# Idle transposes in the tails of the first batches, five behind each step of two pairs, an earlier layer norm, four residual buffers, and a later end of each part's slots

## The chip, the cores and the metric

The kernel runs on one core of a Trainium2 chip. The metric is the device time of one launch in microseconds (us). PE is TensorE, DVE VectorE, ACT ScalarE, POOL GpSimd, SP SyncE, whose queue (SPq) here only issues DMAs.

## What is computed

One transformer block over 16 batches of 512 tokens, width 256. All data is float32.

```python
h = layernorm(x) * (1 + ca) + sa
x = x + ga * (attention(h) @ w_proj + b_proj)      # 16 heads of 16, rope, causal softmax
h = layernorm(x) * (1 + cb) + sb
combine = route(h)                                  # per token 4 of 16 experts, out of 2 of 4 groups
for e in range(16):
    y_e = silu(h @ w_gate[e].T) * (h @ w_up[e].T) @ w_down[e].T
    out = out + combine[:, e:e + 1] * y_e
x = x + gb * out
```

## The kernel before

Every engine has one program in a fixed order; semaphores join them.

**Attention.** Batch after batch, 16 heads as 8 pairs (p = 0 to 7). A pair has six steps, three per head (`step(h, k)`, lines 735 to 771). A step fills a bank of `ps_t` with scores of pair p (L590) and a bank of `ps_s` with scores of pair p + 2, from which the row maxima are taken (L599, with the mask added in L603). DVE reduces `ps_s` (`row_max`, L1242 and L1245), ACT exponentiates `ps_t` (`exps`, L997), POOL zeroes the masked part (`mask_probs`, L1796 and L1799). `max_rows` (L563) transposes the maxima. In pairs 6 and 7 nothing is filled ahead. After the third step of pair 7 PE transposes the normalised input of the next batch (`h1_transposes`, L727).

**Idle transposes before.** In batches 0 to 3 two transposes of the identity into `ps_m[0]` stand behind each step of pairs 0 to 5 (L739). Nobody reads what they write. Batch 4 and later have none.

**Layer norm of the next batch.** `norm1(b + 1, True)` on DVE takes the moments of `x_in`, at the end of pair 6. POOL raises them to the power -1/2 (`inv_std`, L1808) behind `mask_probs` of head 13. `norm1(b + 1, False)` on DVE, at the start of pair 7, applies them (L1317).

**Tail.** Between the attention of batch b and of b + 1: output projection of b, QKV projection and stacking of b + 1 (`qkv`, `stack`), second layer norm (`norm2`, L1328 and L1333), its transposes (`h2_transposes`, L848), router logits (L855), the first twelve fills of `ps_s` of batch b + 1 (`fill_s`) with their maxima.

**Experts.** Tokens are sorted by expert through DRAM in four parts of four batches. `scatter` on POOL (L1819) writes the rows of a batch during the next batch's attention; `fill_pads` on SP fills each expert's region up with zeros (L455, 16 DMAs, in pair 5 of the next part's first batch). Then 40 duos (two tiles of 128 rows each) per part go through gate, up and down matmuls. A duo's work lies in a slot: `slot_piece(q, 0..3)` on PE puts the pieces of duo q (`a_transposes` L660, `gate_up` L651, `x_transposes` L636, `down` L669) between attention steps or in the tail. `plan()` hands out the slots; `END_PAIR` is the last pair of the next part's first batch that gets one, and where `part_end` stands. Part 3 has no attention beside it: its 40 duos run one after the other at the end, after 12 kept duos of part 2.

**SP.** `slot(q)` stores the result of duo q - 1 (`store_rows`, L440) and then loads the rows of duo q + 3 (`load_rows`, L430), each behind its wait. `load_residual` (L472, L474) loads a 128-token tile of `xc` (two buffers, and waits until the buffer was stored), `store_out` (L479) stores it.

**Combine.** POOL gathers four rows per token (`gather`, L1835), DVE weighs and sums them (`weigh`, L1291 and L1294); `add_stream` on DVE or POOL adds them to `xc`. 20 of the 36 tiles left over at the end are handled between the last 40 duos (`left(s)`, one every second duo), 16 after them.

Of the kernel before, what the change touches and what calls it, by code (L numbers as in the profile page):

```python
# [71 lines left out]
TAIL_PLACES = (4, 7)  # L72
MORE_PLACES = (1, 3, 5, 6)
BEGIN_PLACE = 4
END_PAIR = 6
RANK_PAIR = 1
TABLE_PAIR = 5
TILE_TABLE_PAIR = 3
# [81 lines left out]
def build(nc, x, wqkv, wproj, bproj, rw, rbias, wex, ct, wmod, cosq, sinq, tril_bias, ident, zeros, iota, tile_no, region,  # L160
# [5 lines left out]
    with ExitStack() as ctx:  # L166
        def sb(name, shape, dt=F32):
            return ctx.enter_context(nc.sbuf_tensor(name, shape, dt))
# [7 lines left out]
        def signals(name, per, n=2):  # L176
            return [signal(f"{name}{i}", per) for i in range(n)]
# [69 lines left out]
        aT = sb("aT", [P, 2, 2, P])  # L247
        ye = sb("ye", [P, 2, 2, DIM])
        yg = sb("yg", [P, YG_BUFS, TOP_K, DIM])
        xc = sb("xc", [P, 2, DIM])  # L250
        gate_b = sb("gate_b", [P, 2, DIM])

        stacks = OT[:, :, :].rearrange("p g n -> p (g n)").rearrange("p (s h r) -> p s h r", s=2, r=STRIP)
# [100 lines left out]
        ye_ready = signal("ye_ready", 1)  # L354

        gathered = signals("gathered", 16 * TOP_K, YG_BUFS)
        xc_loaded = signals("xc_loaded", 16)
        out_stored = signals("out_stored", 16)
        gateb_loaded = signals("gateb_loaded", 16)
        summed = signal("summed", TOP_K)  # L360
        gated = signal("gated", 1)
# [25 lines left out]
        def _(sp):  # L387
# [52 lines left out]
                sp.dma_start(dst, ye[:, q % 2, :, :]).then_inc(ye_stored[q % 2].sem, 16)  # L440

            def slot(q):
                if not first_duo(q):
                    store_rows(q - 1)
                if DUO_PART[min(q + 3, ALL_DUOS - 1)] == DUO_PART[q] and q + 3 < ALL_DUOS:
                    load_rows(q + 3)

            def fill_pads(k, experts=range(EXPERTS)):

# [15 lines left out]

            def load_residual(c, t):
                n = combine_no(c, t)
                wait(sp, out_stored[n % 2], n // 2, 0)
                if t == 0:
                    if c >= 2:  # L470
                        sp.wait_ge(gated.sem, combine_no(c - 1, 0))
                    sp.dma_start(gate_b[:, c % 2, :], gate_rows(c, 1, 2).rearrange("p o d -> p (o d)"))\  # L472
                        .then_inc(gateb_loaded[c % 2].sem, 16)
                sp.dma_start(xc[:, n % 2, :], x1_dram[c, t * P:(t + 1) * P, :]).then_inc(xc_loaded[n % 2].sem, 16)  # L474

            def store_out(c, t):
                n = combine_no(c, t)
                sp.wait_ge(out_ready.sem, n + 1)
                sp.dma_start(out[c, t * P:(t + 1) * P, :], xc[:, n % 2, :]).then_inc(out_stored[n % 2].sem, 16)  # L479

            def store_x1(b):
                sp.wait_ge(x1_ready.sem, x1_ready.at(b, 2))
# [60 lines left out]
            store_rows(ALL_DUOS - 1)  # L543
            for s in range(EARLY_TILES, LEFT_TILES + 2):
                left(s)
            for i in range(2):
                sp.wait_ge(out_stored[i].sem, out_stored[i].at(BATCH * TILES // 2, 0))


        @block.tensor  # L550
        def _(pe):
# [17 lines left out]
            def fill_both(b, t_fill, s_fill):  # L569
# [31 lines left out]
                if s_fill is not None:  # L601
                    for lo, hi, n in (((3 * P, SEQ, P),), ((0, 3 * P, 3 * P),), ((2 * P, 3 * P, P),))[k % 3]:
                        ins = mm(s_bank[:, lo:hi], idn_h[:], mask_h[:, 0:n], start=False, stop=True, skip_group_check=True)  # L603
                    ins.then_inc(s_filled.sem, 1)


            def values(b, g, part):

# [122 lines left out]
            def attention(b):  # L731
                for p in range(PAIRS):
                    h0, h1, ahead = 2 * p, 2 * p + 1, p + 2 < PAIRS
                    slots = PAIR_SLOTS.get((b, p), [])
                    def step(h, k):
                        fill_both(b, (h, k), (p + 2, T_FILLS * (h % 2) + k) if ahead else None)
                        if b < PARTS[0] and ahead:
                            for c in range(2):
                                nc.tensor.transpose(ps_m[0][:, c * P:(c + 1) * P], idn[:], idn[:])  # L739

                    step(h0, 0)
                    if slots:
                        slot_piece(slots[0], 0)
                    if p + 1 < PAIRS:
                        max_rows(b, p + 1)
                    step(h0, 1)
                    if slots:
                        slot_piece(slots[0], 1)
                    if len(slots) == 2:
                        slot_b(slots[0])  # L750
                    step(h0, 2)
                    if p and p % 2 == 0:
                        values(b, p // 2 - 1, 0)
                    if p + 1 == PAIRS and b < LAST:
                        pe.wait_ge(s_used.sem, s_used.at(b, PAIRS * S_FILLS))
                        h1_transposes(b + 1)
                    step(h1, 0)
                    if p == RANK_PAIR and b:
                        rank(b - 1)
                    if p and p % 2 == 0:  # L760
                        values(b, p // 2 - 1, 1)
                    if len(slots) == 2:
                        slot_piece(slots[1], 0)
                    elif slots:
                        slot_piece(slots[0], 2)
                    step(h1, 1)
                    if len(slots) == 2:
                        slot_piece(slots[1], 1)
                    elif slots:
                        slot_piece(slots[0], 3)  # L770
                    step(h1, 2)
                    if len(slots) == 2:
                        slot_b(slots[1])
                    if p == TABLE_PAIR and b and PART_OF[b] != PART_OF[b - 1]:
                        pe.wait_ge(ot_ready.sem, ot_ready.at(b, 2))
                        table_rows(PART_OF[b - 1])
                    if p == END_PAIR and PART_OF[b] >= 2 and PART_OF[b] != PART_OF[b - 1]:
                        part_end(PART_OF[b] - 2)
                if b < LAST:
                    qkv(b + 1, 0)  # L780
                values(b, HEADS // OG - 1, 0)
                values(b, HEADS // OG - 1, 1)
# [76 lines left out]
            def tail(b):  # L859
# [35 lines left out]
                if b and PART_OF[b] != PART_OF[b - 1]:  # L895
                    part_begin(PART_OF[b - 1])
                tail_unit(8)
                h2_transposes(b, 0)
                if more:
                    stack(n, 2, 0)  # L900
# [17 lines left out]
                for i in range(4):  # L918
                    if more:
                        fill_s(n, 0, 1 + i)  # L920
                    if late is not None:
                        slot_piece(late, i)
                if more:
                    fill_s(n, 0, 5)
                    fill_s(n, 1, 0)
                    max_rows(n, 0)
                    for k in range(1, S_FILLS - 1):
                        fill_s(n, 1, k)


            pe.wait_ge(consts_in.sem, 176)
# [302 lines left out]
        def _(ve):  # L1234
# [62 lines left out]
            def add_stream(c, t):  # L1297

                n = combine_no(c, t)
                y = yg[:, n % YG_BUFS, TOP_K - 1, :]  # L1300
                ve.wait_ge(summed.sem, summed.at(n + 1, 0))
                if t == 0:
                    ve.wait_ge(gateb_loaded[c % 2].sem, gateb_loaded[c % 2].at(c // 2 + 1, 0))
                tt(y, y, gate_b[:, c % 2, :], ALU.mult).then_inc(gated.sem, 1)
                ve.wait_ge(gated.sem, n + 1)
                ve.wait_ge(xc_loaded[n % 2].sem, xc_loaded[n % 2].at(n // 2 + 1, 0))
                tt(xc[:, n % 2, :], xc[:, n % 2, :], y, ALU.add).then_inc(out_ready.sem, 1)  # L1307

            def norm1(b, first):
                if first:  # L1310
# [38 lines left out]
            def attention(b):  # L1349

                for p in range(PAIRS):
# [18 lines left out]
                    if p + 1 < PAIRS:  # L1370
                        maxima_in(b, p + 1)
                    router_part(0)
                    if ahead:
                        row_max(b, p + 2, 1)
                        row_max(b, p + 2, 2)
# [12 lines left out]
                    router_part(3)  # L1388
                    if p == 2 and b:
                        place_tokens(b - 1)  # L1390
                    if b < LAST and p == 6:
                        norm1(b + 1, True)
                    if first and p == 6:
                        rows_table(PART_OF[b - 1])
                    if b in COMBINE and p >= 6:
# [394 lines left out]
        def _(po):  # L1790
# [48 lines left out]
            def add_stream(c, t):  # L1839

                n = combine_no(c, t)
                y = yg[:, n % YG_BUFS, TOP_K - 1, :]
                po.wait_ge(summed.sem, summed.at(n + 1, 0))
                if t == 0:
                    po.wait_ge(gateb_loaded[c % 2].sem, gateb_loaded[c % 2].at(c // 2 + 1, 0))
                po.tensor_tensor(y, y, gate_b[:, c % 2, :], ALU.mult).then_inc(gated.sem, 1)
                po.wait_ge(gated.sem, n + 1)
                po.wait_ge(xc_loaded[n % 2].sem, xc_loaded[n % 2].at(n // 2 + 1, 0))
                po.tensor_tensor(xc[:, n % 2, :], xc[:, n % 2, :], y, ALU.add).then_inc(out_ready.sem, 1)

            def stack_constants(b):

# [6 lines left out]
            def attention(b):  # L1859
                c = COMBINE.get(b)  # L1860
                for h in range(HEADS):
                    if c is not None and h in GATHERS:
                        for i in GATHERS[h]:
                            gather(c, i // TOP_K, (i % TOP_K,))
                    if b and h in SCATTERS:
                        for i in SCATTERS[h]:
                            scatter(b - 1, i // TOP_K, (i % TOP_K,))
                    mask_probs(b, h)
                    if b < LAST and h == 13:
                        inv_std(b + 1, ln1, rstd1)  # L1870
                if c is not None:
                    add_stream(c, 0)
# [97 lines left out]
```

## Time and profile before

| | |
|---|---|
| median of 3 runs (lowest to highest) | 2405.59 us (2397.28 to 2407.64) |
| the profiled execution | 2402.27 us, its span 2400.5 us |
| mean granted clock of TensorE | 0.897 |
| busy: PE, DVE, ACT, POOL | 85%, 60%, 42%, 37% of the span |

PE is busy for most of the span, but its clock is not always full: a granted clock of 0.5 is 1.2 GHz, 1.0 is 2.4 GHz. The attention of batch b starts with its first exponential (batch 1 at 181.6 us, 2 at 304.6, 3 at 427.7, 4 at 540.3), and its tail ends with the next batch's. The time outside the span is 1.8 us.

### The profile page before, as it was taken

How to read it: one execution, taken by the hardware profiler on the slowest of the kernel's cores; microseconds unless marked ns; L12 is line 12 of the kernel's file. 1: busy time of each engine (PE TensorE's matmuls, PEld its weight loads, DVE VectorE, ACT ScalarE, POOL GpSimd, SP SyncE). 2: the span in 40 equal slices, each digit the busy share in tenths (PEclk: the TensorE clock that was granted, in tenths of full speed). 3: DMA queues.
4: the chain of work that ended last, by engine and by line, in shares of the span. 5: the costliest groups of instructions: out<-in, count | busy, mean ns of one | idle time of the engine just before them, and what ended most of it. 6: DMA issues, size and time to landing. Idle time of an engine off the chain costs nothing. (4 is left out here: it accounts for less than half of the span.)

```text
span 2400.5 us, 38111 instructions
## 1 busy us (share of the span) xinstructions
PE 2050.5 (85%) x11440; PEld 1292.2 (54%) x11440; DVE 1432.2 (60%) x3610; ACT 996.6 (42%) x2037; POOL 876.9 (37%) x1234
## 2 busy tenths in 40 slices
PE   6989797988898999999998989898999998778830
PEld 3455555454556656565656555655556565555620
DVE  3656564657565656575766666676766665334444
ACT  3433333434355344444454545444444444334310
POOL 1214132414132141414262626353444535334446
PEclk9877878887899899999999999999898989899975
DMA  5010101112031212223232424143423233467654
GB/s 195 1 36 34 38 29 42 36 36 69 25 114 49 88 63 84 76 71 114 81 122 80 132 63 140 51 135 93 123 73 117 89 97 100 148 179 211 198 155 142
DMA packets 172243, 223.91 MB, mean 93 GB/s; under 512 B 21872, under 2 KB 151552, under 8 KB 170512
## 3 DMA queue, kind: packets, MB, share of 16 engines
q1 hardware_dynamic: 147472, 154.33, 20.7%
q0 software_dynamic: 24576, 67.14, 9.0%
q8 instruction: 102, 1.67, 0.3%
q14 instruction: 93, 0.76, 0.1%
HBM read 129.03 MB, written 100.75 MB: 96 GB/s over the span
## 5 line engine op out<-in xcount | busy, mean ns | idle before, releaser
L997 ACT ACTIVATE probs<-ps_t 128x512 f32<-128x512 f32 (+1 forms) x768 | 399.4, 525 | 523.0 <-PE ps_t L590 517.3
L1245 DVE TENSOR_REDUCE mmax<-ps_s 128x1 f32<-128x512 f32 (+1 forms) x512 | 318.2, 621 | 195.1 <-PE ps_s L603 187.0
L1796 POOL TENSOR_SCALAR_AFFINE_SELECT probs<-probs 128x384 f32<-128x384 f32 x256 | 135.8, 530 | 802.0 <-ACT probs L997 800.5
L599 PE MATMUL ps_s<-KT,QT 64*128 64x256 f32 (+2 forms) x1024 | 411.4, 444 | 14.4 <-ACT KT L987 11.2
L590 PE MATMUL ps_t<-QT,KT 64*128 64x256 f32 (+2 forms) x1024 | 378.6, 418 | 20.3 <-ACT probs L997 8.8
L651 PE MATMUL ps_m<-w_exp,hT 128*128 x1280 | 353.0, 408 | 17.8 <-issue 14.0
L1835 POOL DMA_INDIRECT yg<-sorted_y,row_y x256 | 248.9, 972 | 186.5 <-DVE xc L1307 65.0
L1819 POOL DMA_INDIRECT sorted_x<-h_tok,place_u x256 | 250.2, 977 | 104.5 <-issue 67.1
L590 PEld LDWEIGHTS ps_t<-QT,KT 64*128 64x128 f32 x1024 | 179.0, 197 | 199.7 <-issue 143.9
L651 PEld LDWEIGHTS ps_m<-w_exp,hT 128*128 128x128 f32 x1280 | 231.4, 199 | 74.7 <-issue 51.8
L599 PEld LDWEIGHTS ps_s<-KT,QT 64*128 64x128 f32 x1024 | 190.3, 207 | 57.0 <-ACT KT L987 16.1
L1242 DVE TENSOR_REDUCE mmax<-ps_s 128x2 f32<-128x512 f32 x256 | 176.7, 690 | 72.4 <-PE ps_s L603 67.0
L603 PE MATMUL ps_s<-mask_h,idn_h 128*128 128x128 bf16 (+1 forms) x768 | 219.0, 285 | 0.0
L1804 POOL TENSOR_TENSOR work<-work 128x512 f32<-128x512 f32 x64 | 87.1, 1361 | 321.3 <-DVE work L1421 321.3
L810 PE MATMUL ps_t<-idn,OT 128*128 128x128 f32 x1024 | 152.8, 299 | 30.5 <-ACT QT L987 13.6
L669 PE MATMUL ps_y<-w_exp,aT 128*128 x640 | 169.5, 388 | 2.4 <-ACT aT L987 2.4
L603 PEld LDWEIGHTS ps_s<-mask_h,idn_h 128*128 128x128 bf16 x768 | 74.8, 97 | 177.1 <-issue 172.7
L624 PE MATMUL ps_o<-probs,V 128*17 128x512 f32 (+3 forms) x2048 | 164.6, 446 | 1.9 <-POOL probs L1799 1.9
L1276 DVE SCALAR_TENSOR_TENSOR gt<-gt,ps_m 128x256 f32<-128x256 f32 x160 | 66.4, 415 | 154.0 <-ACT gt L1011 147.4
L810 PEld LDWEIGHTS ps_t<-idn,OT 128*128 128x128 f32 x1024 | 125.9, 153 | 52.8 <-issue 32.9
L1011 ACT ACTIVATE gt<-ps_m 128x256 f32<-128x256 f32 x160 | 61.3, 383 | 193.0 <-PE ps_m L651 193.0
L791 PE MATMUL ps_s<-w_qkv,probs 128*128 128x512 f32 x256 | 134.7, 653 | 3.8 <-ACT probs L1092 1.7
(177 smaller groups left out, 3033.7 us busy)
## 6 DMA issues: line engine op xcount, KB each, us to landing
xs<-sorted_x SPq DMA_DIRECT2D x320, 128.0 KB
sorted_y<-ye SPq DMA_DIRECT2D x160, 256.0 KB
x_in<-x SPq DMA_DIRECT2D x16, 512.0 KB, 4.5
x<-x SPq DMA_DIRECT2D x16, 512.0 KB, 3.9
x_dram<-x SPq DMA_DIRECT2D x16, 512.0 KB, 5.2
sorted_x<-zeros SPq DMA_DIRECT2D x64, 128.0 KB
xc<-x_dram SPq DMA_DIRECT2D x64, 128.0 KB
y<-xc SPq DMA_DIRECT2D x64, 128.0 KB, 2.1
```

Source lines behind the costliest of these rows:

```text
L590: t_last = mm(t_bank[:, at:at + SEQ - q0], KT[t_rows, t_pair, kt * P:(kt + 1) * P], QT[t_rows, t_pair, q0:SEQ], start=True, stop=True)
L599: mm(s_bank[:, at:at + n], QT[s_rows, p, qt * P:(qt + 1) * P], keys, start=True, stop=False, skip_group_check=True)
L603: ins = mm(s_bank[:, lo:hi], idn_h[:], mask_h[:, 0:n], start=False, stop=True, skip_group_check=True)
L624: ins = mm(ps_o[r0:r0 + HD + 1, kt * P:SEQ], V[:, kt, h, :], probs[:, h % PROB_BUFS, KT_AT[kt]:KT_AT[kt] + n], start=kt == 0, stop=kt == T ...
L651: ins = mm(ps_m[q % 2][:, j * GATE_UP:(j + 1) * GATE_UP], hT[:, q % 2, KC * j + c, :], w_exp[:, bass.ds(offsets[q, j] + c * GATE_UP, GATE_ ...
L669: ins = mm(ps_y[:, j * DIM:(j + 1) * DIM], aT[:, q % 2, j, :], w_exp[:, bass.ds(offsets[q, j] + KC * GATE_UP, DIM)], start=True, stop=True)
L810: ins = nc.tensor.transpose(bank[:, j * P:(j + 1) * P], src[:, 2 * p:2 * p + 2, :].rearrange("p h r -> p (h r)"), idn[:])
L997: nc.scalar.activation(probs[:, h % PROB_BUFS, at:at + n], ps_t[:, f % 2, 0:n], ACT.Exp, scale=SCALE)\
L1242: ins = nc.vector.tensor_reduce(mmax[:, h, 0:2], ps_s[:, f % 2, :].rearrange("p (t n) -> p t n", t=2), AX_X, ALU.max)
L1245: ins = nc.vector.tensor_reduce(mmax[:, h, qt:qt + 1], ps_s[:, f % 2, 0:(qt + 1) * P], AX_X, ALU.max)
L1819: po.indirect_dma_start(out=sorted_x[k % 2][:, :], out_offset=bass.IndirectOffsetOnAxis(ap=place_u[:, t, j:j + 1], axis=0), in_=h2_tok[:, ...
L1835: po.indirect_dma_start(out=yg[:, n % YG_BUFS, j, :], out_offset=None, in_=sorted_y[k % 2][:, :], in_offset=bass.IndirectOffsetOnAxis(ap=r ...
```

## The change

There are six edits.

1. `idle(count)` issues that many idle transposes, now over four column blocks of `ps_m[0]`. In batches 0 to 3: 16 ahead of `h2_transposes(b, 0)` in the tail, 6 behind each of four fills, 2 behind each of the last five fills. In the attention: two behind each step of pairs 0 to 5 in batches 0 to 4, but five in pairs 0 and 1 of batches 1 to 4.
2. `norm1(b + 1, True)` moves from the end of pair 6 to behind `maxima_in` of pair 6, and `inv_std` from head 13 to head 12.
3. `END_PAIR` is 7: one duo of parts 0 and 1 each moves from a tail (batches 5 and 9) to pair 7 of batches 8 and 12, `part_end` with it.
4. `slot(q)` on SP loads first and stores then.
5. `xc` has four buffers in place of two, with their semaphores.
6. `store_rows` of a part's last duo moves with `END_PAIR`.

```diff
-END_PAIR = 6
+END_PAIR = 7
+XC_BUFS = 4
@@ sync
             def slot(q):
+                if DUO_PART[min(q + 3, ALL_DUOS - 1)] == DUO_PART[q] and q + 3 < ALL_DUOS:
+                    load_rows(q + 3)
                 if not first_duo(q):
                     store_rows(q - 1)
-                if DUO_PART[min(q + 3, ALL_DUOS - 1)] == DUO_PART[q] and q + 3 < ALL_DUOS:
-                    load_rows(q + 3)
@@ load_residual (store_out, add_stream and the last waits likewise)
-                wait(sp, out_stored[n % 2], n // 2, 0)
+                wait(sp, out_stored[n % XC_BUFS], n // XC_BUFS, 0)
@@ tensor
+            def idle(count):
+                for c in range(count):
+                    nc.tensor.transpose(ps_m[0][:, (c % 4) * P:(c % 4 + 1) * P], idn[:], idn[:])
@@ attention, step
-                        if b < PARTS[0] and ahead:
-                            for c in range(2):
-                                nc.tensor.transpose(ps_m[0][:, c * P:(c + 1) * P], idn[:], idn[:])
+                        if b <= PARTS[0] and ahead:
+                            idle(5 if b and p < 2 else 2)
@@ tail
                 tail_unit(8)
+                if b < PARTS[0]:
+                    idle(16)
                 h2_transposes(b, 0)
...
                     if late is not None:
                         slot_piece(late, i)
+                    elif b < PARTS[0]:
+                        idle(6)
...
                     for k in range(1, S_FILLS - 1):
                         fill_s(n, 1, k)
+                        if b < PARTS[0]:
+                            idle(2)
@@ vector, attention
                     router_part(0)
+                    if b < LAST and p == 6:
+                        norm1(b + 1, True)
...
                     if p == 2 and b:
                         place_tokens(b - 1)
-                    if b < LAST and p == 6:
-                        norm1(b + 1, True)
@@ gpsimd, attention
-                    if b < LAST and h == 13:
+                    if b < LAST and h == 12:
                         inv_std(b + 1, ln1, rstd1)
```

## Rows read from the trace of the kernel before

**Rows 1.** The page's slices: TensorE's granted clock in tenths, 60 us each.

```profile
PEclk9877878887899899999999999999898989899975
```

**Rows 2.** Busy time by stretch; the figure after the POOL entry is the granted clock.

```profile
181.60:304.60 123.00, 107.62 (x587) 63.70 (x587) 71.47 (x178) 44.91 (x87) 36.38 (x57) 0.79 0.10 35
...
427.70:540.30 112.60, 96.97 (x588) 57.06 (x587) 70.27 (x179) 44.72 (x88) 36.16 (x57) 0.89 0.11 38
181.60:202.70 21.10, 21.10 (x88) 12.64 (x88) 12.46 (x30) 6.39 (x13) 3.25 (x8) 0.50 0.00 1
427.70:442.20 14.50, 13.98 (x88) 8.62 (x88) 11.48 (x27) 6.31 (x12) 2.75 (x7) 0.88 0.00 1
427.70:465.10 37.40, 35.87 (x265) 19.81 (x264) 27.14 (x58) 16.75 (x32) 14.98 (x27) 0.95 0.08 29
540.30:585.40 45.10, 41.02 (x205) 19.64 (x205) 30.86 (x77) 16.57 (x33) 15.44 (x28) 0.66 0.17 50
158.30:161.60 3.30, 3.30 (x19) 3.30 (x16) 0.33 (x1) 2.54 (x6) 1.26 (x1) 0.50 0.42 133
161.80:165.00 3.20, 2.35 (x21) 2.07 (x20) 2.14 (x10) 1.86 (x5) 0.00 (x0) 1.00 0.00 0
124.10:181.60 57.50, 48.88 (x228) 31.14 (x228) 33.41 (x95) 17.98 (x37) 7.84 (x10) 0.80 0.10 33
486.00:540.30 54.30, 45.22 (x227) 28.10 (x226) 33.20 (x95) 17.48 (x37) 7.84 (x10) 0.88 0.10 34
```

**Rows 3.** Line 739, all idle transposes; then two of them in batches 1 and 3.

```profile
L739 PE MATMUL ps_m<-idn x288: 272/277/423, 65.2 to 470.6; 128*128 128x128 f32 x144
...
186.77 0.64 PE L739 MATMUL ps_m<-idn 128*128 128x128 f32 x2
...
437.84 0.39 PE L739 MATMUL ps_m<-idn 128*128 128x128 f32 x2
```

**Rows 4.** Line 727's waits from 60 us on; timelines in batches 2, 4 and 12.

```profile
  DVE x_in L1317: 30.1, 15
...
360.98 0.29 POOL L1799 TENSOR_SCALAR_AFFINE_SELECT probs<-probs 128x128 f32<-128x128 f32 x1
...
364.43 1.04 POOL L1808 TENSOR_TENSOR rstd<-vare,half 128x4 f32<-128x4 f32 x1
...
367.23 1.09 PE L727 MATMUL ps_s<-idn,x_in 128*128 128x128 f32 x4 [4.08 <-DVE x_in L1317]
...
603.81 0.44 PE L727 MATMUL ps_s<-idn,x_in 128*128 128x128 f32 x1 [5.35 <-DVE x_in L1317]
...
1637.42 0.45 PE L727 MATMUL ps_s<-idn,x_in 128*128 128x128 f32 x1 [4.29 <-DVE x_in L1317]
```

**Rows 5.** Timeline, tail of batch 1: wait for norm2; first exponential of batch 2.

```profile
281.43 0.90 PE L848 MATMUL ps_o<-idn,h_tok 128*128 128x128 f32 x3 [3.14 <-DVE h_tok L1333]
...
304.64 0.60 ACT L997 ACTIVATE probs<-ps_t 128x512 f32<-128x512 f32 x1 [13.06 <-PE ps_t L590]
```

**Rows 6.** The last 40 duos: PE's waits (us, times, longest), then timelines.

```profile
PE ps_m L636 <- DMA xs<-sorted_x: 13.6, 15, 2.6
...
2149.45 1.05 SPq L479 DMA_DIRECT2D y<-xc  x1
...
2158.29 0.44 SPq L479 DMA_DIRECT2D y<-xc  x1
2161.04 0.33 SPq L474 DMA_DIRECT2D xc<-x_dram  x1
...
2133.40 0.44 PE L660 MATMUL ps_m<-idn,gt 128*128 128x128 f32 x2
...
2150.02 0.44 PE L660 MATMUL ps_m<-idn,gt 128*128 128x128 f32 x2
```

**Rows 7.** SP's queue in batch 8: the fills and what follows them.

```profile
1110.13 20.58 SPq L455 DMA_DIRECT2D sorted_x<-zeros  x16
1130.76 1.09 SPq L440 DMA_DIRECT2D sorted_y<-ye  x2
```

More of the change, by code:

```diff
@@ L249, in build @@
         yg = sb("yg", [P, YG_BUFS, TOP_K, DIM])
-        xc = sb("xc", [P, 2, DIM])
+        xc = sb("xc", [P, XC_BUFS, DIM])
         gate_b = sb("gate_b", [P, 2, DIM])
@@ L356, in build @@
         gathered = signals("gathered", 16 * TOP_K, YG_BUFS)
-        xc_loaded = signals("xc_loaded", 16)
-        out_stored = signals("out_stored", 16)
+        xc_loaded = signals("xc_loaded", 16, XC_BUFS)
+        out_stored = signals("out_stored", 16, XC_BUFS)
         gateb_loaded = signals("gateb_loaded", 16)
@@ L473, in load_residual @@
                         .then_inc(gateb_loaded[c % 2].sem, 16)
-                sp.dma_start(xc[:, n % 2, :], x1_dram[c, t * P:(t + 1) * P, :]).then_inc(xc_loaded[n % 2].sem, 16)
+                sp.dma_start(xc[:, n % XC_BUFS, :], x1_dram[c, t * P:(t + 1) * P, :]).then_inc(xc_loaded[n % XC_BUFS].sem, 16)
             def store_out(c, t):
@@ L478, in store_out @@
                 sp.wait_ge(out_ready.sem, n + 1)
-                sp.dma_start(out[c, t * P:(t + 1) * P, :], xc[:, n % 2, :]).then_inc(out_stored[n % 2].sem, 16)
+                sp.dma_start(out[c, t * P:(t + 1) * P, :], xc[:, n % XC_BUFS, :]).then_inc(out_stored[n % XC_BUFS].sem, 16)
             def store_x1(b):
@@ L545, in _ @@
                 left(s)
-            for i in range(2):
-                sp.wait_ge(out_stored[i].sem, out_stored[i].at(BATCH * TILES // 2, 0))
+            for i in range(XC_BUFS):
+                sp.wait_ge(out_stored[i].sem, out_stored[i].at(BATCH * TILES // XC_BUFS, 0))
         @block.tensor
@@ L1305, in add_stream @@
                 ve.wait_ge(gated.sem, n + 1)
-                ve.wait_ge(xc_loaded[n % 2].sem, xc_loaded[n % 2].at(n // 2 + 1, 0))
-                tt(xc[:, n % 2, :], xc[:, n % 2, :], y, ALU.add).then_inc(out_ready.sem, 1)
+                ve.wait_ge(xc_loaded[n % XC_BUFS].sem, xc_loaded[n % XC_BUFS].at(n // XC_BUFS + 1, 0))
+                tt(xc[:, n % XC_BUFS, :], xc[:, n % XC_BUFS, :], y, ALU.add).then_inc(out_ready.sem, 1)
             def norm1(b, first):
@@ L1847, in add_stream @@
                 po.wait_ge(gated.sem, n + 1)
-                po.wait_ge(xc_loaded[n % 2].sem, xc_loaded[n % 2].at(n // 2 + 1, 0))
-                po.tensor_tensor(xc[:, n % 2, :], xc[:, n % 2, :], y, ALU.add).then_inc(out_ready.sem, 1)
+                po.wait_ge(xc_loaded[n % XC_BUFS].sem, xc_loaded[n % XC_BUFS].at(n // XC_BUFS + 1, 0))
+                po.tensor_tensor(xc[:, n % XC_BUFS, :], xc[:, n % XC_BUFS, :], y, ALU.add).then_inc(out_ready.sem, 1)
             def stack_constants(b):
```

## The prediction

> **What bounds the kernel now.** I read the page's slices first. TensorE's clock is lowest in the first quarter of the run, batches 0 to 4, where no expert work stands between the attention steps, and otherwise dips once per batch [rows 1]. Then I cut the first batches into stretches [rows 2]. The reader is to see that batch 1 takes 123.0 us at a mean clock of 0.79 and batch 3, with the same instructions, 112.6 us at 0.89 (batch 2, by the starts in the table of times, 123.1). The difference is the clock: pairs 0 and 1 of batch 1 take 21.1 us wholly at 1.2 GHz, those of batch 3 take 14.5 us at 0.88 [rows 2]. The kernel is bound by PE's instruction order there, and cold it is slower than DVE and ACT could go.
>
> Two further waits stand on PE's own path. Ahead of line 727 PE waits 30.1 us in 15 batches for the normalised input, 4.08 in batch 2, 5.35 in batch 4 [rows 4]. In the last 40 duos PE waits 13.6 us for rows of `sorted_x` [rows 6], and the launch can't end earlier than those duos allow: the last 16 tiles are gathered only behind the last store.
>
> **Part A, the earlier layer norm.** In batch 2 the -1/2 power starts at 364.43, though POOL was done with the masks of head 12 at 360.98 + 0.29 = 361.27 [rows 4]; between them stood two scatters and the masks of head 13. The moments move to where DVE waited for nothing in pair 6, so they are there in time. The power thus comes 3.2 us earlier, and of the 4.08 us some 0.9 stays. Where the wait is shorter it goes altogether. In batch 4 (5.35) DVE's `rows_table` is in between, and I leave 0.5; in batch 12 (4.29) DVE is itself late with weighing, and moving the moments out of that queue buys about half, so 2.1 stays; batch 8 keeps 0.4, since its PE is full. That is 30.1 - 0.9 - 0.5 - 2.1 - 0.4 = 26 us. Bounds: 0, if ACT or PE's next piece takes over the wait, and 30.1. What could be late behind it: POOL issues the last scatters 1 us later, which only the next batch reads; `gate` of pair 6's slot sits behind the moments, and its result is wanted in the next pair. I take **24 us**.
>
> **Part B, the idle transposes.** One costs PE 0.64 - 0.42 = 0.21 us at 1.2 GHz and 0.39 - 0.28 = 0.11 us at 2.4 GHz [rows 3]. The question is whether they hold the clock. For it: batches 1 to 3 with two behind each step stay at full clock once they reached it, and pairs 0 to 4 of batch 3 ran at 0.95, while batch 4 without them has 0.66 in the same pairs [rows 2]. Also, from 158.3 to 161.6 us PE did little but transposes, cold, and from 161.8 the clock was 1.0 [rows 2]. Against it: the same two per step did not bring pairs 0 and 1 of batch 1 to full clock in 21 us [rows 2]. Five per step are more than twice that, and the tail ahead of them, where the fills wait for DVE, is now filled up too.
>
> The Trainium skill speaks against this part: "TensorE: Matmul & The Clock Gate", Part 4 (PE-mode transpose), says that full clock doesn't engage for transposes, as they don't count as busy in the same way. By that rule the part would be pure cost (first rival below); the two stretches around 161 us don't agree with it.
>
> The gain at full clock: batches 1 and 2 come to batch 3's length, 10.4 + 10.5 = 20.9 us; the tail of batch 0 to that of batch 3, 57.5 - 54.3 = 3.2 us [rows 2]. The fills at the tail's end, cold today, keep ACT waiting 13.06 us [rows 5]; DVE's twelve maxima and its ranking fill most of that, so I take 1.2 us for each of four tails, 4.8 us (bounds 0 and 2 each). Batch 4's pairs 0 to 4 take 45.1 us against 37.4 in batch 3 [rows 2]; a part of the 7.7 is the expert table that DVE computes there, so I take 4.0 (bounds 0 and 7.7).
>
> The cost: 3 more behind 12 steps are 36 x 0.11 = 4.0 us per batch, in four batches. PE has some slack in these steps at full clock, where DVE and ACT set the pace; I take 1.3 per batch, 5.2 us in all (bounds 0 and 16). The 16 ahead of line 848 take 1.8 us and lie inside a wait of 3.14 us for DVE [rows 5]; without that cover they would cost 1.8 in each of four tails. The six behind a fill take 0.66 us, about what DVE needs for its maximum plus ranking. Sum: 20.9 + 3.2 + 4.8 + 4.0 - 5.2 = 27.7 us. The clock's ups and downs fall differently in each execution, and one of the four tails may still go cold (3.7 us): I take **24 us**.
>
> **Part C, SP's queue in the last 40 duos.** Between 2149.45 and 2158.29, so in 8.84 us, SP serves two duos and one residual tile; from 2158.29 + 0.44 to 2161.04, 2.31 us, it stands still, because the load of `xc` waits for the store just issued to the same buffer [rows 6]. Undisturbed, PE needs (2150.02 - 2133.40) / 4 = 4.16 us per duo, 8.31 for two [rows 6]. With four buffers SP has 8.84 - 2.31 = 6.5 us of work in those 8.31 and is no longer the bound. Loading ahead of storing brings the rows still earlier; the store is then behind it by the issue of two loads, and its buffer is wanted only two duos on. The gain is 20 x (8.84 - 8.31) = 10.6 us by the period and at most 13.6 by PE's waits; I take **12 us** (bounds 0 and 13.6). The 12 kept duos, where SP issues fills all the time, gain nothing. Behind the last duo POOL's 64 gathers stay as they are.
>
> **Part D, the moved slots.** A slot leaves the tails of batches 5 and 9 and comes into pair 7 of 8 and 12, with `part_end`: the same instructions at nearly the same price. New is an order: SP's 16 fills run for 20.6 us from 1110.13, and the stores queued behind them go out at 1130.76 [rows 7]. With pair 7 in use, the store of duo 37 stands behind the fills, and ACT's last `y_out` waits for its landing, to about 1133. ACT would be there a few us earlier; but what it does next waits for PE's QKV and value matmuls, which cover it. I take a loss of **2 us** for both batches (bounds: gain 3, loss 8).
>
> **The sum.** 24 + 24 + 12 - 2 = 58 us off the profiled execution's 2402.3, so 2344. The median of the runs shown lies 3.3 us above that execution, and the clock's luck should be the same: **2347 us**.
>
> **Rivals.**
> - *Transposes do nothing for the clock.* For it: batch 1's cold 21 us with two per step [rows 2]. Then pairs 0 and 1 of batches 1 and 2 pay 36 x 0.21 = 7.6 us each, batch 3 pays 4, batch 4 108 x 0.21 = 23, and four tails 34 x 0.21 = 7 less some 3 of slack: 15 + 4 + 23 + 16 = 58 us lost in place of 24 won. With A, C and D that is 2402.3 + 58 - 34 + 3.3 = 2430 us, slower. It decides from the point where B loses more than the 34 us of the others. Chance 0.06.
> - *The tails still go cold, only the attention warms sooner.* DVE paces the fills, and PE's share there may stay too low. Then pairs 0 and 1 rise after some 4 us, batches 1 and 2 gain 4 us each, batch 4 gains 3, batch 3 loses 1: B is 10, the time 2361. Chance 0.22.
> - *PE's wait ahead of line 727 moves on.* ACT must copy both transposes before PE's QKV, and pair 7 has little else. If half of A comes back there, 2359. Chance 0.14.
> - *The last duos are bound otherwise*, by the gathers' DMA traffic beside them or by DVE. C is nothing, the time 2359. Chance 0.13.
> - *The stores behind the fills hold ACT* (part D at its worst, 8 us): 2353, or worse if the tail's start is late with it. Chance 0.05.
>
> The forecast itself has 0.40. Its own range is 2335 to 2358. The range that holds 8 in 10 goes from 2328, where A and B come whole, to 2378, where two of the rivals meet. About 0.5% (12 us) is what a measurement of this kernel can tell from no change. Faster by more than that 0.92, within it 0.03, slower 0.05.
>
> **What the profile after would show.** A: POOL's power right behind head 12's masks, and line 727 waiting under 6 us in all. B: batches 1 to 3 at about 112 us each or less, a clock of 0.9 or more in them, pairs 0 and 1 near 15 to 16 us at full clock. C: no gap in SP's queue between a store of `out` and a load of `xc`, a duo every 4.2 us, and under 3 us of waiting for `sorted_x`. D: in batch 8, ACT's last `ye` copy of the part no later than PE's value matmuls. What would make me wrong: clocks of 0.5 through pairs 0 and 1 in spite of five idle transposes, or PE's waits turning up at the next line.

## The result and the profile after

The changed kernel takes 2377.5 us (median of 6 runs, 2372.2 to 2382.2), the kernel before, run beside it, 2399.8 (6 runs). The ratio is 0.9903, interval 0.9878 to 0.9928: faster by 23 us (17 to 29). I had forecast 58 us. Runs over 1.5% above the fastest of their kernel are left out of every ratio as slow; in the table below this matters for one kernel, the whole without the attention's part of B, where two of twelve runs (2391 and 2396 us) are left out and the ratio would be some 0.002 higher with them. The profiled execution has a span of 2372.7 us, before 2400.5, and a mean granted clock of 0.916, before 0.897.

The page's slices after, the granted clock in tenths; they answer to [rows 1]:

```profile
PEclk9889899999998999999997999899898989999965
```

The first quarter is warmer, as forecast. Now the stretches of the changed kernel that answer to [rows 2] (from, to and length in us, busy time of each engine, granted clock behind POOL's entry): batches 1 and 3, their pairs 0 and 1, those of batch 2, pairs 0 to 4 of batch 4, and the tails of batches 0 and 3.

```profile
180.30:292.30 112.00, 100.80 (x674) 63.98 (x675) 71.57 (x180) 44.96 (x88) 36.52 (x57) 0.96 0.11 39
405.70:517.30 111.60, 100.56 (x674) 63.10 (x674) 70.90 (x180) 44.67 (x88) 36.41 (x57) 0.96 0.11 39
180.30:196.50 16.20, 16.09 (x124) 11.67 (x125) 12.34 (x29) 6.32 (x12) 3.13 (x8) 1.00 0.00 1
405.70:421.90 16.20, 16.09 (x125) 11.69 (x124) 12.37 (x30) 6.38 (x13) 3.22 (x8) 1.00 0.01 2
292.30:310.50 18.20, 18.09 (x124) 13.14 (x124) 12.16 (x27) 6.30 (x13) 3.15 (x8) 0.88 0.00 1
517.30:559.50 42.20, 40.44 (x302) 24.53 (x302) 30.73 (x76) 16.77 (x33) 15.29 (x27) 0.94 0.14 46
123.90:180.30 56.40, 49.16 (x278) 33.06 (x279) 33.36 (x94) 17.77 (x36) 7.85 (x10) 0.92 0.10 36
461.30:517.30 56.00, 48.62 (x278) 32.46 (x279) 33.52 (x95) 17.56 (x37) 7.86 (x10) 0.93 0.11 37
```

The reader is to see several things. Batch 1 went from 123.0 to 112.0 us, which looks like the forecast. But pairs 0 and 1 of batch 3 went from 14.5 us at a clock of 0.88 to 16.2 us at 1.00 [rows 2]: a higher clock and a longer time, with PE busy for 16.09 of the 16.20 us. Batch 2 did not start warm: its pairs 0 and 1 take 18.2 us at 0.88, and its pair 0 alone 9.6 us at 0.77. And the tails have 0.92 and 0.93 in place of 0.80 and 0.88, yet take 56.4 and 56.0 us in place of 57.5 and 54.3. Pairs 0 to 4 of batch 4 came down from 45.1 to 42.2 us, at 0.94 in place of 0.66.

Part A's place, PE's wait for the normalised input from 60 us on (us, times, longest), against 30.1 us in 15 batches [rows 4], then batches 2 (POOL's masks of head 12 and its power), 4 and 12 in the timeline; what an entry waited for stands in brackets:

```profile
PE ps_s L733 <- DVE x_in L1328: 6.4, 3, 2.9
...
344.30 0.53 POOL L1807 TENSOR_SCALAR_AFFINE_SELECT probs<-probs 128x384 f32<-128x384 f32 x1
345.04 1.04 POOL L1819 TENSOR_TENSOR rstd<-vare,half 128x4 f32<-128x4 f32 x1
...
347.67 1.69 PE L733 MATMUL ps_s<-idn,x_in 128*128 128x128 f32 x8 [0.77 <-DVE x_in L1328]
...
576.00 1.94 PE L733 MATMUL ps_s<-idn,x_in 128*128 128x128 f32 x8 [2.79 <-DVE x_in L1328]
...
1614.07 1.75 PE L733 MATMUL ps_s<-idn,x_in 128*128 128x128 f32 x8 [2.86 <-DVE x_in L1328]
```

Part C's place, SP's queue and PE's `a_transposes` in the last 40 duos, against [rows 6]:

```profile
2137.63 0.47 SPq L480 DMA_DIRECT2D y<-xc  x1
2138.14 0.46 SPq L475 DMA_DIRECT2D xc<-x_dram  x1
```

```profile
2131.75 0.44 PE L666 MATMUL ps_m<-idn,gt 128*128 128x128 f32 x2
...
2152.50 0.44 PE L666 MATMUL ps_m<-idn,gt 128*128 128x128 f32 x2
```

The load of `xc` stands right behind the store of `out`, where before there were 2.31 us. The two PE entries are five duos apart, 4.15 us each. From 2094 to 2279 us PE waits for nothing but its own sequencer ahead of line 642; the 13.6 us of waiting for `sorted_x` are gone. From the `a_transposes` of the first of the 40 duos to those of the last PE takes 162.8 us (2110.8 to 2273.6), before 174.1 (2129.3 to 2303.4).

Part D's place, ACT in batch 8, and PE's value matmuls there:

```profile
1101.06 0.60 ACT L998 ACTIVATE ye<-ps_y 128x512 f32<-128x512 f32 x1 [7.71 <-DMA sorted_y<-ye]
1102.03 0.39 ACT L998 ACTIVATE V<-ps_s 128x256 f32<-128x256 f32 x1
```

```profile
1096.16 1.03 PE L799 MATMUL ps_s<-w_qkv,probs 128*128 128x256 f32 x4
```

ACT's last `ye` copy waits 7.71 us for the store behind the 16 fills, and the values, done on PE at 1097.19, are copied at 1102.03 only.

### The profile page after: what moved, and what is told of

Read it like the earlier page. It is cut to its first block and busy times, and to the rows that moved or that the text cites. A ratio compares the mean times of both kernels' runs of the same rounds, so it can differ in the third digit from the quotient of the medians.

```text
span 2372.7 us, 38944 instructions
## 1 busy us (share of the span) xinstructions
PE 2059.4 (87%) x11856; PEld 1313.5 (55%) x11856; DVE 1433.4 (60%) x3610; ACT 996.7 (42%) x2037; POOL 879.7 (37%) x1234
## 3 DMA queue, kind: packets, MB, share of 16 engines
q1 hardware_dynamic: 147472, 154.33, 21.1%
## 5 line engine op out<-in xcount | busy, mean ns | idle before, releaser
L600 PE MATMUL ps_s<-KT,QT 64*128 64x256 f32 (+2 forms) x1024 | 401.2, 433 | 12.6 <-ACT KT L998 11.2
L591 PE MATMUL ps_t<-QT,KT 64*128 64x256 f32 (+2 forms) x1024 | 365.3, 405 | 17.4 <-ACT probs L1008 7.1
L591 PEld LDWEIGHTS ps_t<-QT,KT 64*128 64x128 f32 x1024 | 172.2, 190 | 191.3 <-issue 143.1
L815 PE MATMUL ps_t<-idn,OT 128*128 128x128 f32 x1024 | 147.5, 291 | 32.9 <-ACT QT L998 15.5
L815 PEld LDWEIGHTS ps_t<-idn,OT 128*128 128x128 f32 x1024 | 120.5, 149 | 55.4 <-issue 34.9
L796 PE MATMUL ps_s<-w_qkv,probs 128*128 128x512 f32 x256 | 129.5, 631 | 4.0 <-ACT probs L1103 2.2
```

The lines of the kernel that those rows point to most:

```text
L591: t_last = mm(t_bank[:, at:at + SEQ - q0], KT[t_rows, t_pair, kt * P:(kt + 1) * P], QT[t_rows, t_pair, q0:SEQ], start=True, stop=True)
L600: mm(s_bank[:, at:at + n], QT[s_rows, p, qt * P:(qt + 1) * P], keys, start=True, stop=False, skip_group_check=True)
L815: ins = nc.tensor.transpose(bank[:, j * P:(j + 1) * P], src[:, 2 * p:2 * p + 2, :].rearrange("p h r -> p (h r)"), idn[:])
```

## The experiments

All kernels below the first row were timed in five rounds beside the kernel before, with 6 or 12 runs each; the us against it are the ratio's distance from 1 times some 2396 us, the median of the kernel before, with the interval. "Late tails" are those of batches 4 to 14. "b1-3" is the length of batches 1 to 3 together in the profiled execution, by the first exponentials.

| kernel | ratio (interval) | us against before | b1-3 |
|---|---|---|---|
| the whole change | 0.9903 (0.9878 to 0.9928) | -23 (-29 to -17) | 337.0 |
| A alone | 0.9900 (0.9875 to 0.9926) | -24 (-30 to -18) | 337.5 |
| B alone | 1.0039 (1.0020 to 1.0057) | +9 (+5 to +14) | 362.0 |
| C alone | 0.9983 (0.9957 to 1.0008) | -4 (-10 to +2) | 355.0 |
| D alone | 0.9976 (0.9954 to 0.9999) | -6 (-11 to 0) | 351.8 |
| A, C, D | 0.9885 (0.9852 to 0.9918) | -28 (-35 to -20) | 337.7 |
| B's tails alone | 1.0042 (1.0013 to 1.0070) | +10 (+3 to +17) | 355.8 |
| B's attention alone | 1.0028 (1.0002 to 1.0054) | +7 (0 to +13) | 352.5 |
| A, C, D, five in pairs 0 and 1 | 0.9911 (0.9882 to 0.9940) | -21 (-28 to -14) | 345.5 |
| whole without the attention's part of B | 0.9863 (0.9836 to 0.9890) | -33 (-39 to -26) | 334.2 |
| A in batches 0 to 3 alone | 0.9939 (0.9908 to 0.9971) | -15 (-22 to -7) | 337.5 |
| A, C, D, late tails' idles | 0.9794 (0.9760 to 0.9828) | -49 (-58 to -41) | 337.7 |
| the same and two in batch 4 | 0.9794 (0.9764 to 0.9823) | -49 (-57 to -42) | 337.7 |
| the same, idles in all tails | 0.9788 (0.9751 to 0.9825) | -51 (-60 to -42) | 340.9 |
| late tails' idles, D undone | 0.9828 (0.9792 to 0.9863) | -41 (-50 to -33) | 337.7 |
| the whole change and late tails' idles | 0.9779 (0.9739 to 0.9819) | -53 (-62 to -43) | 348.1 |

**The parts one by one.** A alone:

```diff
-                    if b < LAST and h == 13:
+                    if b < LAST and h == 12:
```

and the call of `norm1(b + 1, True)` at its new place.

> Part A alone: layer norm of the next batch one head earlier on POOL and at the top of pair 6 on DVE, everything else as before. The forecast on record: 24 us less, so about 2376 us against 2400, spread over all 15 batches by their waits. The theory formed from the two traces (T2): the wait goes nearly everywhere, so pair 7 of batches 1 to 4 is 3 to 4 us shorter and that of later batches 1 us, but in batches 5 to 14 the lengths do not follow, because TensorE's clock falls in the second half of their tails; in all 12 to 16 us, about 2386. Rival (the wait moves on into the next pair or the tail at once, also in batches 1 to 4): under 6 us.

It gave 24 us, the size on record. B alone (all `idle` calls of the change, nothing else):

> Part B alone: all added idle transposes. The forecast on record: 24 us less, about 2376 us, with batches 1 and 2 each 10 us shorter and the four tails some 2 us each. T2: pairs 0 and 1 of batches 1 and 2 bring some 4 us each and batch 4 about 4, the tails 0 to 1 each, batch 3 loses 1 to 3: 14 to 18 us, about 2384. Rival of the record (transposes do nothing for the clock): 58 us more.

It cost 9 us: no theory had that. In the 29 runs of the kernel before beside it the time falls by 17 us per 0.01 of mean clock (correlation -0.94); B's 12 runs have 0.0125 more clock than these (0.9136 against 0.9011) and are 11 us longer in the mean. Pair 0 of batch 1, before and then with B alone, shows how that can be:

```profile
181.60:191.20 9.60, 9.60 (x40) 5.21 (x40) 6.35 (x14) 3.20 (x7) 1.71 (x4) 0.50 0.00 0
```

```profile
187.50:197.10 9.60, 9.60 (x58) 6.78 (x59) 6.13 (x12) 3.21 (x7) 1.65 (x4) 0.77 0.01 2
```

The five raise the clock from 0.50 to 0.77, and the 18 more matmuls on PE use up all that this gives: 9.60 us both times. C alone (the `slot` order and `XC_BUFS = 4`) and D alone:

```diff
-END_PAIR = 6
+END_PAIR = 7
```

> Part C alone: four buffers for the residual rows, the load of rows ahead of the store in SP's list. The forecast on record: 12 us less, all in the last 40 duos, about 2388 us. T2: 9 us, as the last phase of the changed kernel was 9.0 us shorter than before, about 2391. Rival (the last duos are bound by the gathers' traffic or by DVE, and the 9 us came from how the phase before them ended): under 3 us.

> Part D alone: the slot of pair 7 is used in the last batches of the parts (8 and 12), so batches 5 and 9 have one slot less in the tail. The forecast on record: 2 us more (gain 3, loss 8 as bounds), about 2402 us. T2: batches 8 and 12 are 2 to 5 us longer, batches 5 and 9 2 us shorter, sum 3 us more. Rival (the store behind the 16 fills holds ACT and the tail's start): 8 us more, visible as a start of the experts' piece in batch 8 that is over 3 us late.

C alone is two edits, the load ahead of the store and the four buffers; no run parts them. The last phase, from batch 15's first exponential, takes 441.8 us with C alone. Over all profiles of this study it takes 437.8 to 441.8 in the ten kernels with C (mean 440.1) and 447.7 to 454.3 in the seven without (mean 451.2): 11 us, while the median of C alone shows 4 with an interval that ends at 10. D alone gained 6 us (0 to 11), against the forecast and the theory formed from the two traces. The four parts alone add up to -25 us, the whole gave -23. The tails of batches 5 and 9, before (first two lines) and with D alone (last two), show where:

```profile
735.50:799.70 64.20, 58.30 (x281) 39.07 (x280) 35.68 (x100) 22.98 (x48) 7.84 (x10) 0.82 0.16 48
1255.70:1312.80 57.10, 50.59 (x282) 34.79 (x281) 36.04 (x103) 22.88 (x49) 17.13 (x21) 0.96 0.23 69
```

```profile
730.90:785.90 55.00, 47.76 (x262) 32.46 (x261) 34.77 (x99) 21.38 (x44) 7.87 (x10) 0.96 0.13 38
1249.70:1304.70 55.00, 47.75 (x263) 32.47 (x263) 35.32 (x101) 21.36 (x44) 17.05 (x21) 0.96 0.20 59
```

Each tail lost 2.1 us of slot, and batch 5's also its stretch at 1.2 GHz, 27 us long. Pair 7 of batches 8 and 12 took 2.7 and 3.1 us more. But the missing cold stretch can't be put down to D: in the kernel with A, C and D the tail of batch 5 has one of 27 us again and takes 62.1 us. Without the idles in the late tails, that tail takes 57.2 to 64.3 us in seven profiles without D, and 55.0 to 62.1 in five with it.

**The whole without B**, and the two halves of B alone. First A, C and D together:

> The changed kernel without part B: A, C and D together, the idle transposes as before. Alone the parts gave -24 (A), +9 (B), -4 (C) and -6 us (D), which add up to what the whole change gave. If they add up here too (theory: parts are independent, B is the one step that failed), this kernel is 33 us under before, about 2363 us, and some 10 us under the changed kernel. Rival (B pays only with A, as batches 1 and 2 of the two traces suggest, and lost alone by an unlucky clock): this kernel is slower than the changed one, 2385 us or more.

```diff
+                if b < PARTS[0]:
+                    idle(16)
                 h2_transposes(b, 0)
...
+                    elif b < PARTS[0]:
+                        idle(6)
...
                         fill_s(n, 1, k)
+                        if b < PARTS[0]:
+                            idle(2)
```

> Before with only the tail's share of part B: 16 idle transposes ahead of the h2 transposes and 6 or 2 behind the fills, in batches 0 to 3. The record: 8 us less less a little cost, and the next pairs 0 and 1 warm. Theory now: they warm the next pair 0 but cost what they take in the tail, +3 to +8 us. Rival (the tails are where part B paid): -8 us.

```diff
-                        if b < PARTS[0] and ahead:
...
+                        if b <= PARTS[0] and ahead:
+                            idle(5 if b and p < 2 else 2)
```

> Before with only the attention's share of part B: five idle transposes behind each step of pairs 0 and 1 in batches 1 to 4 and two in the other pairs of batch 4. The record: most of B's gain, about 16 us less. Theory now: batches 1 and 2 gain where they were cold, but at full clock pairs 0 and 1 take 7.5 + 8.7 us with five against some 7.3 + 7.1 with two, which takes back 1.8 us in each batch; batch 4 gains 3 to 4: 0 to +6 us in the sum. Rival (the attention is fine and the tail's 16 and 6 alone cost the 9 us): -6 us or better.

A, C and D gave 28 us, the whole with B 23; the 4 us between them are within the intervals. Both halves of B cost alone, the tail's 10, the attention's 7 (0 to 13, so only just told from nothing). Stretches of the kernel with A, C and D: batches 1 and 3, and pairs 0 and 1 of batch 1.

```profile
171.90:284.50 112.60, 99.09 (x587) 58.86 (x588) 70.68 (x178) 44.91 (x87) 36.62 (x57) 0.88 0.11 38
...
397.10:509.60 112.50, 100.16 (x589) 59.81 (x587) 70.21 (x179) 45.23 (x87) 36.46 (x57) 0.86 0.11 38
171.90:186.40 14.50, 13.99 (x87) 8.60 (x88) 11.47 (x27) 6.32 (x12) 2.77 (x7) 0.87 0.00 1
```

This is the reading that decides. Without any of B's transposes, batches 1 and 3 take 112.6 and 112.5 us: the length of batch 3 before, to which B was to bring them. So it is in every profile with A and without B (six kernels, 18 batches, 337.5 to 337.7 us for each three).

**Five against two on top of A.**

```diff
                         if b < PARTS[0] and ahead:
-                            idle(2)
+                            idle(5 if b and p < 2 else 2)
```

> A, C and D as in the kernel without B, plus five idle transposes in place of two behind each step of pairs 0 and 1 in batches 1 to 3, and nothing else of B. The record: pairs 0 and 1 warm, batches 1 to 3 shorter. Theory now: part A alone already brings these batches to 112.5 us with 7.4 + 7.1 us in the two pairs, the first partly cold, and five transposes make them about 7.5 + 8.7 us (or 9.2 + 8.7 where pair 0 starts cold): +1.7 to +3.5 us in each, 5 to 10 us slower than the kernel without B, about 2372. Rival (a warmer tail repays them): no slower than it.

The other way round, the whole change with its attention as before:

> The changed kernel with the five idle transposes taken out (two in batches 0 to 3 as before, none in batch 4), its tail idles kept. Theory (each half of B costs a little on top of A): batches 1 to 3 have 7.1 us in pair 1 in place of 8.7, about 3 to 5 us less than the changed kernel, batch 4 2 us more. Rival (the five hold the clock that the tails' idles have raised): batches 1 to 3 fall back to cold pairs, 6 us or more above it.

Five cost 6 us in the first comparison (medians 2374.4 and 2365.0, ratios 0.0026 apart with 0.0044 of uncertainty, from the two intervals by squares) and 10 in the second (0.0040 with 0.0037). With the 7 alone that is a cost each time, but each is close to the edge of its uncertainty, and two of the three hardly pass it: the times alone barely tell it. The profiles do. Pairs 0 and 1 of batches 1 and 3 without the five, in the second kernel:

```profile
177.20:190.40 13.20, 12.55 (x88) 7.67 (x88) 11.52 (x28) 6.30 (x12) 2.81 (x7) 1.00 0.00 1
402.60:415.80 13.20, 12.54 (x88) 7.66 (x88) 11.52 (x28) 6.29 (x12) 2.83 (x7) 1.00 0.00 1
```

At full clock two per step make 13.2 us, five 16.2. The half cold 14.5 of the kernel with A, C and D lie below the warm 16.2: from such a start no clock repays five. It could from the wholly cold 21.1 us of batch 1 before [rows 2], but those are gone with A, and pair 0 is mostly not warm with five either. In the profiles of the five kernels with five per step, pair 1 stands at 1.00 in all 19 batches, pair 0 in 4 of them; in the other 15 it has 0.76 to 0.84 and takes 8.9 to 9.7 us.

**A in the first batches alone**

```diff
-                    if b < LAST and h == 12:
+                    if b < LAST and h == (12 if b < PARTS[0] else 13):
```

and `norm1` likewise.

> Part A in batches 0 to 3 alone. In every profile with part A and without B batches 1 to 3 take 337.6 us together, in the three without A and B 351.7 to 358.8. Theory: A's gain lies there, direct in pair 7 (3 to 4 us a batch) and through the clock of the next pairs 0 and 1 (the rest), while the later batches' 1 us each is lost in their cold tails: 18 to 22 us less, about 2375. Rival (A's gain is the sum of its waits over all 15 batches, as the record has it): batches 0 to 3 hold 12 of the 24 us by that sum, about 2383.

15 us with an interval of 7 to 22: both numbers lie in it. At least a good part of A's 24 us is made in four batches of fifteen; how much the later ones bring stays open. In the profiled executions batches 5 to 11 take 900.7 us with A early, 901.6 with A everywhere and 900.9 before, though pair 7 is 0.5 to 1.2 us shorter in each with A everywhere.

**Idle transposes where the clock still falls.** In the late tails it falls 37 to 41 us behind the attention's last exponential in nearly every batch, for a few us or for 27. `idle_in(bank, count)` issues idle transposes into a bank that is free at that point.

```diff
+                if more and b >= PARTS[0]:
+                    idle_in(ps_s[:, 0, :], 8)
                 if more:
                     pe.wait_ge(stack_ready.sem, stack_ready.at(n, 4 * TILES))
...
+                    elif more and b >= PARTS[0]:
+                        idle_in(ps_t[:, 0, :], 2)
...
+                        if b >= PARTS[0]:
+                            idle_in(ps_t[:, 0, :], 2)
```

> A, C and D without B, and idle transposes in the tails of batches 4 to 14 instead: 8 into the free score bank ahead of the wait for the stacked rows, 2 behind each of the first fills where no expert slot stands between them and 2 behind each later one, into the free bank of the transposed scores. In these tails TensorE's clock falls at +37 to +39 us and again at +52 to +57 in nearly every batch of every trace, for 3.4 to 27.3 us. If idle transposes keep it up, 1 to 3 us a batch, 12 to 30 us less than the kernel without B. Rival (as in the early tails, they cost what they take: the stretches are paced by the fills' own chain): 5 to 15 us more.

It gave 21 us over A, C and D (2343.7 against 2365.0; ratios 0.0091 apart with 0.0047). Tail of batch 10, the 13 us around the fall of its clock, and the following pair 0, without them:

```profile
1341.80:1403.90 62.10, 55.29 (x263) 36.16 (x263) 35.37 (x100) 21.36 (x44) 17.06 (x21) 0.81 0.21 62
1379.00:1392.00 13.00, 11.55 (x39) 7.49 (x39) 7.36 (x36) 3.05 (x6) 1.09 (x1) 0.56 0.14 45
1403.90:1413.00 9.10, 8.89 (x44) 5.87 (x43) 5.70 (x14) 4.68 (x10) 2.56 (x4) 0.79 0.43 133
```

and with them:

```profile
1334.40:1389.90 55.50, 49.40 (x282) 34.31 (x281) 35.09 (x100) 21.44 (x45) 17.06 (x21) 0.97 0.22 67
1371.50:1384.50 13.00, 12.10 (x58) 8.60 (x58) 9.76 (x44) 4.35 (x8) 1.09 (x1) 0.87 0.21 63
1389.90:1397.80 7.90, 7.67 (x46) 4.90 (x46) 6.24 (x15) 4.77 (x11) 2.94 (x4) 1.00 0.53 176
```

Pair 0 is 7.8 or 7.9 us in batches 5 to 12 where it was 9.0 to 9.6, and no tail of 62 us is left. Batches 5 to 11 take 877.4 us in place of 901.1.

Four variants of it: two transposes behind each step of batch 4 (`b <= PARTS[0]`), that and the same idles in the tails of batches 0 to 3, `END_PAIR` back at 6, and the late idles added to the whole change.

> The kernel with idle transposes in the late tails (A, C, D, no B), plus one piece of B: two idle transposes behind each step in batch 4. Theory: batch 4, which had 1.2 GHz in pairs 0 and 1 and parts of 2 and 4 (7.5 + 9.6 + 10.4 + 7.8 + 9.8 us), gets 1 to 4 us shorter, about 2341. Rival (they cost what they warm): no change.

> The same, with the late tails' idle transposes in the tails of batches 0 to 3 too (8 ahead of the wait for the stacked rows, 2 behind each fill, in place of B's 16 ahead of the h2 transposes and 6 behind a fill). Theory: tails 0 to 3 are cold at a clock of 0.79 to 0.83 from +35 us or so in the kernel without B, and with work of the right amount there they and the next pair 0 get 1 to 4 us shorter each: 5 to 15 us less than the kernel before it. Rival (early tails have too few matmuls around the fills, so the transposes cost their time and the clock stays): 0 to 8 us more, as B's own tail idles did.

> The kernel with idle transposes in the late tails, with part D undone (the last slots of the parts end at pair 6 as before). Alone D gave 6 us less, of which 9 us lay in batch 5's tail, which stood at 1.2 GHz for 27 us with its late slot. Theory: with the late tails kept warm that gain is gone and only D's cost in batches 8 and 12 stays, so this kernel is 3 to 6 us faster than the one with D. Rival (D's gain is the slot itself): 4 to 6 us slower.

> The whole changed kernel plus the idle transposes in its late tails. Theory: B costs some 4 us in the early batches in this context too, and the late tails' idles give their 21 us: 2348 to 2355 us, a little above the same kernel without B (2344). Rival (B pays 5 us or more once the rest is warm): below 2340.

None differs from its base beyond the intervals: 0.9794, 0.9788, 0.9828 and 0.9779 against 0.9794. So the theory that D costs once the tails are warm is not borne out (undoing it gave 0.0034 more, with 0.0050 of uncertainty), and whether B costs or pays once the late tails are warm isn't told. In batch 4 the profile shows no gain either (120.9 us against 120.5). The kernel with A, C, D and the late idles beats both kernels of this case, with 2343.7 us.

## Why the prediction was wrong

**A was right in size, in part by luck**: 24 forecast, 24 measured, and the wait fell to 6.4 us (forecast under 6). Batch 2's rest was 0.77 (0.9 forecast), batch 12's 2.86 (2.1), batch 4's 2.79 (0.5, where DVE's other work cost more than I gave it). But the way was in part another, one that the sum of waits doesn't hold. The three early batches became 17.6 us shorter (337.6 against a mean of 355.2 in the three profiles without A and B), and of these only 9 us lie in pair 7 (16.7 against 25.6). Pairs 0 and 1 behind it went from a mean of 51.6 to 43.7 us: with a short wait ahead of them they start in the same way each time, warm from the middle of pair 0. That this is the cause is argued from six profiles of six, and no run changed the wait alone. In batches 5 to 11 the shorter waits left no trace in the lengths (901.6 against 900.9 us).

**B failed, and with it the forecast.** 24 us forecast, 9 us lost alone. Within the whole it lost 4 (0.9903 against 0.9885, 0.0042 of uncertainty), with the late tails warm it gained 4 (0.9779 against 0.9794, 0.0053): neither is told from nothing, and a gain of 24 is outside all three. Taking B as zero gives the forecast 2371, near the 2377 measured. One term came about as forecast: pairs 0 to 4 of batch 4 take 42.2 us in the whole and 45.2 with A, C and D, 3.0 of the 4.0 taken. The others failed.
- "batches 1 and 2 come to batch 3's length, 10.4 + 10.5 = 20.9 us". They did, but A alone does it. I read the 123.0 and 112.6 us of one execution as what these batches are [rows 2]; without A and B the nine such batches I have since seen run from 112.6 to 123.3, 118.4 in the mean. That room, 17.6 us in three batches, was A's, and I counted it for B.
- "PE has some slack in these steps at full clock, where DVE and ACT set the pace; I take 1.3 per batch". At full clock the two pairs take 16.2 us with five and 13.2 with two: 3.0 us per batch, and 9 of the 4.0 x 3 = 12 us that the bound without slack gives for three batches. I had listed 16 for four as the bound.
- The tails, 3.2 + 4.8 us: their clock rose (0.80 to 0.92 in batch 0's), their time hardly changed. The four tails (0 to 3) take 222.0 us after, 224.6 before, and 222.5 with A, C and D; with B alone, at its one profile, 234.8. ACT's wait for the next batch's first exponential, 13.06 us before [rows 5], is 15.09 after. The term "0.66 us, about what DVE needs for its maximum plus ranking" was wrong. After, tail of batch 1: PE's score matmuls and, once, the idle transposes behind them, then ACT's first exponential of batch 2.

```profile
280.37 0.50 PE L600 MATMUL ps_s<-KT,QT 64*128 64x512 f32 x1
...
280.87 0.82 PE L611 MATMUL ps_m<-idn 128*128 128x128 f32 x6
...
281.62 0.50 PE L600 MATMUL ps_s<-KT,QT 64*128 64x256 f32 x2
...
288.59 0.80 PE L600 MATMUL ps_s<-KT,QT 64*128 64x256 f32 x2
...
290.18 0.68 PE L600 MATMUL ps_s<-KT,QT 64*128 64x384 f32 x1
...
291.45 0.79 PE L600 MATMUL ps_s<-KT,QT 64*128 64x512 f32 x1
...
292.27 0.60 ACT L1008 ACTIVATE probs<-ps_t 128x512 f32<-128x512 f32 x1 [15.09 <-PE ps_t L591]
```

The last fills ahead of that exponential without B, cold from 387 on (A, C and D, tail of batch 2):

```profile
394.25 0.79 PE L600 MATMUL ps_s<-KT,QT 64*128 64x256 f32 x2
...
395.40 0.69 PE L600 MATMUL ps_s<-KT,QT 64*128 64x384 f32 x1
...
396.35 0.79 PE L600 MATMUL ps_s<-KT,QT 64*128 64x512 f32 x1
```

A fill with six behind it takes 1.25 us at full clock, one with none 1.05 at half (2.10 for the two from 394.25 to 396.35). And where the clock fell all the same, with two behind each, it is 1.43 (2.86 for the two from 288.59 to 291.45). DVE's maxima took 0.56 to 0.69 us each there and waited for PE in between.

The rival "the tails still go cold, only attention warms sooner", with B at 10, was the nearest, and is too kind as well. "Transposes do nothing for the clock" is refuted: with the five, pair 1 stands at 1.00 in every batch profiled, where in batch 1 before it was at 0.50, and the late idles raise pair 0 behind batch 10's tail from 0.79 to 1.00. The Trainium skill, "TensorE: Matmul & The Clock Gate", Part 4 (PE-mode transpose), holds that full clock doesn't engage for transposes, as they don't count as busy in the same way; the windows of this case disagree, and the measurement decides. The clock rose, if not everywhere, as part B wanted; the time did not fall with it.

**C**: 12 forecast, 4 measured alone (interval up to 10), 11 by the last phase of seventeen profiles. The median also holds the clock's luck in the 1900 us ahead of that phase: C's load order acts there too, but batches 5 to 11 take 900.9 us with it and without. C's twelve runs had 0.0048 less clock than those of before; on the line of 17 us per 0.01 that is 8 us, an estimate. All the signs in the trace came as forecast: no gap in SP's queue, 4.15 us per duo, no wait for `sorted_x`.

**D**: 2 us lost forecast, 6 gained alone (bound: a gain of 3; the interval runs from 0 to 11). By the lengths, "the same instructions at nearly the same price" holds: 2.7 + 3.1 us more in the pairs, 2 x 2.1 less in the tails, 1.6 lost. The step that failed is that the clock has no term in it: the profile's cold stretch of 27 us in batch 5's tail is gone, and the twelve runs had 0.0030 more clock than before's, by the same line 5 us of the 6, again an estimate. Whether D brings that clock or it was luck stays open. The cost in batch 8 was real: ACT is held by the fills, later than I said, not hidden by the value matmuls. In the final kernel's context D's sign isn't told.

## What to carry to other kernels

Before idle work is added to hold a clock, time the stretch at full clock with and without it: where the engine is busy for the whole stretch, idle instructions cost most of their length (3.0 us of 4.0 here), and a half cold stretch can be the shorter one. Put it where the engine waits and the clock falls, in the amount of that wait. And don't count one gain twice: before costing an edit against the length of a stretch, look at what the other edits do to that stretch, and take its length from more than one execution.

## What the runs showed of the hardware

Most of the spread between runs of one kernel goes with the granted clock: 29 runs of before go from 2380 to 2409 us and lie along a line of 17 us per 0.01, correlation -0.94. In the kernel with A, C and D the tails of batches 7 and 10, with the same work on PE (263 or 264 matmuls), take 55.8 us at a clock of 0.93 and 62.1 at 0.81, the second with a stretch of 27 us at 1.2 GHz. So one execution can show two like batches 10 us apart (112.6 and 123.3 us among the nine above). And the clock as a mean over the run says nothing when the amount of PE work changes: B alone ran 0.0125 higher and 11 us longer.
